# The largest weight scale found through DRAM and VectorE instead of a GpSimd reduction over partitions

**Trace summary.** How to read it: one execution, slowest core, us unless ns; L and a number is a source line. 1 busy time by engine, 2 the same in 40 slices (tenths; PEclk the granted TensorE clock), 3 DMA queues, 4 the chain that set the end, 5 groups by cost and what they waited for, 6 DMA issues and landing times.

```text
span 1555.7 us, 21345 instructions
## 1 busy us (share of the span) xinstructions
PE 1532.7 (99%) x7598; PEld 765.6 (49%) x7598; DVE 863.0 (55%) x1358; ACT 258.7 (17%) x550; POOL 430.3 (28%) x407
## 2 busy tenths in 40 slices
PE   8799999999999999999999999999999999999998
PEld 7689954444444444444444444444444444444442
DVE  6698744555464555554645555545555555464435
ACT  5578730000010101010101010101010101010110
POOL 2465454222131222221312223222222131222200
PEclk9899999999999999999999999999999999999999
DMA  6466652212121212121212121212121121120114
GB/s 187 119 180 194 155 128 60 45 41 45 34 51 24 54 30 44 40 44 34 51 24 54 30 44 41 44 34 51 24 54 30 37 47 40 38 45 19 28 54 176
DMA packets 220733, 96.09 MB, mean 62 GB/s; under 512 B 190368, under 2 KB 212640, under 8 KB 220704
## 3 DMA queue, kind: packets, MB, share of 16 engines
q10 hardware_dynamic: 171072, 50.08, 15.8%
q1 hardware_dynamic: 49632, 45.63, 9.7%
HBM read 37.49 MB, written 8.39 MB: 29 GB/s over the span
## 4 chain that ended last, share of the span: by engine, by line
PE 95%; issue 2%; DVE 1%; DMA 1%; POOL 0%; ACT 0%; ACTq 0%; DVEq 0%; POOLq 0%
PE bank L660 19%; PE bank L661 19%; PE bank L662 19%; PE bank L692 10%; PE bank L693 9%; PE bank L694 9%; PE bank L633 2%; PE bank L645 1%; PE bank L611 1%; PE bank L598 1%; PE bank L622 1%; PE bank L607 1%; PE bank L699 1%; DMA shared<-in_L_xattn_Wo_dram 0%; PE bank L698 0%
## 5 line engine op out<-in xcount | busy, mean ns | idle before, releaser
L918 DVE SCALAR_TENSOR_TENSOR acc<-bank,y_scale,acc 128x512 f32<-128x512 f32 x672 | 499.0, 750 | 595.3 <-PE bank L694 572.0
L365 POOL TENSOR_TENSOR shared<-shared 128x512 f16<-128x512 f32 x84 | 120.8, 1439 | 895.4 <-ACT shared L521 895.4
L660 PE MATMUL bank<-xT,w_even 128*128 128x512 f16 x704 | 266.8, 379 | 1.0 <-DMA w_even<-w_nat 1.0
L662 PE MATMUL bank<-xT,w_even 128*128 128x512 f16 x704 | 266.8, 379 | 0.0
L661 PE MATMUL bank<-xT,w_even 128*128 128x512 f16 x704 | 266.8, 379 | 0.0
L692 PE MATMUL bank<-shared 128*128 128x512 f16 x672 | 255.2, 380 | 0.1
L660 PE MATMUL bank<-xT,shared 128*128 128x512 f16 x672 | 254.9, 379 | 0.0
L661 PE MATMUL bank<-xT,shared 128*128 128x512 f16 x672 | 254.7, 379 | 0.0
L662 PE MATMUL bank<-xT,shared 128*128 128x512 f16 x672 | 254.7, 379 | 0.0
L693 PE MATMUL bank<-shared 128*128 128x512 f16 x672 | 254.7, 379 | 0.0
L694 PE MATMUL bank<-shared 128*128 128x512 f16 x672 | 254.7, 379 | 0.0
(11 more groups left out here) (79 smaller groups left out, 1153.4 us busy)
## 6 DMA issues: line engine op xcount, KB each, us to landing
raw<-in_L_ffn_w_dram SPq DMA_DIRECT2D x109, 128.0 KB, 2.2
acc<-in_x_dram SPq DMA_DIRECT2D x16, 512.0 KB, 4.4
shared<-in_ctx_dram SPq DMA_DIRECT2D x16, 512.0 KB, 3.7
out_dram<-acc SPq DMA_DIRECT2D x16, 512.0 KB, 2.6
xT<-xT ACTq DMA_DIRECT2D x14, 512.0 KB, 3.9
raw<-in_L_ffn_w_dram SPq DMA_DIRECT2D x21, 256.0 KB, 3.0
shared<-w_nat ACTq DMA_TRANSPOSE x43, 4.3
w_even<-w_nat ACTq DMA_TRANSPOSE x22, 4.3
```

Of the source, the lines that this page charges most:

```text
L365: nc.gpsimd.tensor_tensor(h_lo[at[1]][:, o:o + TW], h32[t % 2], h_hi[at[1]][:, o:o + TW], ALU.subtract).then_inc(s_hlo, 1)
L660: nc.tensor.matmul(dst, w_hi, x_hi, start=(k == 0), stop=False)
L662: return nc.tensor.matmul(dst, w_lo, x_hi, start=False, stop=(k == K - 1))
L918: nc.vector.scalar_tensor_tensor(out=a, in0=y, scalar=y_scale[:, 0:1], in1=a, op0=ALU.mult, op1=ALU.add).then_inc(s_acc, 1)
```

**Timings so far.**

| what | value |
|---|---|
| time, median of 3 | 1559.31 us (1559.2 to 1560.83) |
| span of the profiled execution, first to last instruction | 1555.7 us |
| busy: PE / DVE / POOL / ACT | 1532.7 / 863.0 / 430.3 / 258.7 us |
| PE share of the chain that ended last | 95% |
| PE busy from 20 to 40 us | 18.97 of 20 us, granted clock 1.00 |
| PE busy from 40 to 60 us | 9.46 of 20 us, granted clock 0.74 |
| PE busy from 60 to 80 us | 20.00 of 20 us, granted clock 1.00 |
| issue to landing, load of one batch of x (512 KB) | 4.4 us median |
| issue to landing, store of one batch (512 KB) | 2.6 us median |
| issue to landing, first loads of scales (43 KB) | 2.6 us median |

**Task.**

```python
x = x + xattn(layernorm(x), ctx, ctx, Wq, bq, Wk, bk, Wv, bv, Wo, bo)   # x, ctx: (16, 128, 1024) f32
x = x + ffn(layernorm(x), w1, s1, w2, s2, w3, s3)

def xattn(xq, xk, xv, ...):            # projections mix the 128 rows of each batch: W @ x[b] + b[:, None]
    q, k, v = proj(Wq, bq, xq), proj(Wk, bk, xk), proj(Wv, bv, xv)
    # 8 heads are slices of 128 of the 1024 columns; scores are 128 x 128 per batch and head
    p = softmax(einsum("hbdk,hbek->hbde", qh, kh) / sqrt(128))
    return proj(Wo, bo, einsum("hbde,hbek->hbdk", p, vh))

def ffn(x, w1, s1, w2, s2, w3, s3):    # hidden = 2752, dim = 1024
    # each int32 holds a packed byte of two signed 4-bit values; a scale s goes with each group of 64
    W1, W3, W2 = dequant(w1, s1), dequant(w3, s3), dequant(w2, s2)
    return (silu(x @ W1.T) * (x @ W3.T)) @ W2.T
```

**Patch.** The reduction over the partitions is no longer an instruction of GpSimd. SyncE writes `smax` to DRAM, waits, and reads all 384 values back into every partition (into a part of `w13_even` that is not yet in use); VectorE reduces them at the head of `powers`. SyncE does this after the loads of batches 2 and 3 and before those of batch 4. `powers` goes from batch 2 to batch 3, `unpack` of the first weights from 3 to 4, their scaling from 4 to 5, the second weights from 5 to 6. On GpSimd `normalise_scales` goes from before batch 3 to behind it, and the first two splits go from batches 5 and 6 to 6 and 7.

```diff
--- before.py
+++ after.py
@@ -198,6 +198,10 @@
                 return 3 * NT - 2, 0, (3 * NT - 2) // 2
             return 3 * num(at) + m, (3 * at[1] + m) % 2, 3 * at[0] + (3 * at[1] + m) // 2
 
+        s_top = nc.dram_tensor("s_top", (P, 3), fp32, kind="Internal").ap()
+        top_row = w13_even[:, 0:6 * P].bitcast(fp32)
+        s_top_out, s_top_in = sem("s_top_out"), sem("s_top_in")
+
         w1_rows = w1.rearrange("(h c) j -> h c j", c=K)
         w3_rows = w3.rearrange("(h c) j -> h c j", c=K)
         w2_rows = w2.rearrange("(m p r) j -> p m r j", p=P, r=ROWG)
@@ -256,7 +260,15 @@
                     sp.dma_start(s2_sb[:, 2 * m:2 * m + 2, 0:ROWG], pairs[m]).then_inc(s_scales, 16)
             load_weights((0, 0), 0)
             load_weights((0, 0), 1)
-            with sp.Fori(1, B // 2) as u:
+            load_batch((1, 0))
+            load_batch((1, 1))
+
+            sp.wait_ge(s_smax, 5)
+            sp.dma_start(s_top, smax[:, :]).then_inc(s_top_out, 16)
+            sp.wait_ge(s_top_out, 16)
+            with nc.allow_non_contiguous_dma(reason="the largest scales, once"):
+                sp.dma_start(top_row, s_top.rearrange("(a p) n -> a (p n)", a=1).to_broadcast([P, 3 * P])).then_inc(s_top_in, 16)
+            with sp.Fori(2, B // 2) as u:
                 load_batch((u, 0))
                 load_batch((u, 1))
             load_weights((0, 0), 2)
@@ -375,15 +387,13 @@
             rstd_1((0, 1))
             att_step((0, 0), first=True)
             att_step((0, 1))
-            pool.wait_ge(s_smax, 5)
-            nc.gpsimd.partition_all_reduce(smax_all[:, :], smax[:, :], P, bass.bass_isa.ReduceOp.max).then_inc(s_smax_all, 1)
             att_step((1, 0))
+            att_step((1, 1))
             normalise_scales()
-            att_step((1, 1))
             att_step((2, 0))
-            att_step((2, 1), first_tile=0)
-            att_step((3, 0), first_tile=1)
-            att_step((3, 1))
+            att_step((2, 1))
+            att_step((3, 0), first_tile=0)
+            att_step((3, 1), first_tile=1)
             with pool.Fori(4, B // 2 - 1) as u:
                 att_step((u, 0))
                 att_step((u, 1))
@@ -960,6 +970,8 @@
 
             def powers():
 
+                dve.wait_ge(s_top_in, 16)
+                nc.vector.tensor_reduce(smax_all[:, :], top_row.rearrange("p (q n) -> p n q", n=3), AX.X, ALU.max).then_inc(s_smax_all, 1)
                 dve.wait_ge(s_smax_all, 1)
                 nc.vector.tensor_scalar(smax_all[:, :], smax_all[:, :], TINY, None, ALU.max).then_inc(s_pow, 1)
                 dve.wait_ge(s_pow, 1)
@@ -991,11 +1003,13 @@
 
             att_step((0, 0), first=True, between=largest_scales)
             att_step((0, 1), between=largest_scales_2)
-            att_step((1, 0), between=powers)
-            att_step((1, 1), between=lambda: unpack((0, 0), 0))
-            att_step((2, 0), between=scale_first)
-            att_step((2, 1), between=lambda: weights((0, 0), 1))
-            with dve.Fori(3, B // 2 - 1) as u:
+            att_step((1, 0), between=lambda: None)
+            att_step((1, 1), between=powers)
+            att_step((2, 0), between=lambda: unpack((0, 0), 0))
+            att_step((2, 1), between=scale_first)
+            att_step((3, 0), between=lambda: weights((0, 0), 1))
+            att_step((3, 1))
+            with dve.Fori(4, B // 2 - 1) as u:
                 att_step((u, 0))
                 att_step((u, 1))
             last = B // 2 - 1
```

**Estimate beforehand.** The prediction took TensorE to bound the kernel, so its idle time counts. Removing the hole, -12.7 us, plus 1.5 us for what is added gave -11.2 us: 1548.1 us, 8 times in 10 between 1546.0 and 1552.0.

**Outcome.** The edit hardly moved the run time (-0.33%).

| | before | after |
|---|---|---|
| time, median of 6 runs | 1559.26 us (1558.58 to 1560.83) | 1554.12 us (1552.75 to 1559.03) |
| span of the profiled execution | 1555.7 us | 1550.8 us (its own time: 1552.75 us) |

The ratio of after to before is 0.9967, with a 95% interval of 0.9955 to 0.9979: 5.1 us less, and the interval holds 3.3 to 7.0 us. The runs of after lie 6.3 us apart, those of before 2.3 us, and the profiled execution is the shortest of after; what its trace shows as lost is therefore at the low end of what the runs lose.

What follows compares the result with a forecast made beforehand.

Steps and rivals of the forecast that it cites:

- What bounds the kernel: Attention steps and feed-forward stage: both bound by TensorE, so what counts is TensorE's idle time.
- The hole and its cause: Batch 2's attention step: GpSimd's reduction, with gaps of 5.73 and 7.55 us, idles TensorE; 12.7 us can go.
- The term of 1.5 us for what is added: SyncE's round trip before batch 4's loads: VectorE held about 2 us, TensorE loses 0 to 3 us, counted 1.5.
- the strongest way to be slower: GpSimd's two gaps stay or return at its next instruction, late load adds 3 us: 1562.5 us; slower 0.02.

**Why the prediction missed.**

The forecast was 1548.1 us, 1546.0 to 1552.0; measured were 1554.12. The direction was right and the gain less than half of the 11.2 us forecast.

*What bounds the kernel* was right. TensorE works for 1532.7 us before and 1533.6 after, and what the change does to the time is what it does to TensorE's idle time in the attention steps.

*The hole and its cause* were right; a step here is from the K projection of one batch (a group of 16 matmuls) to that of the next. The forecast put the gaps of 5.73 and 7.55 us around GpSimd's reduction down to that one instruction, and 12.7 us to the hole. Its 12.7 takes one end of the step from the timeline and the other from the chain of waits, which puts the same group 0.16 us later (62.83 for 62.67 us); in the timeline alone the step is 23.28 us and the hole 12.6. With nothing but that instruction replaced in the kernel before, both gaps vanish, the step goes from 23.28 to 10.71 us, and the kernel takes 1546.89 us, 12.4 us less. This is the main cause of the measured gain, and the feed-forward stage passes a change on, as forecast: 5.1 us at the K projection of batch 4 are 4.9 us at the end of the profiled executions. The Trainium skill, GPSIMD Engine Reference, 2.1 Instruction dispatch, says that the first call to a freshly loaded GpSimd kernel pays about 6 us for loading its code, without an instruction in the profile. The trace agrees with 5.73 us ahead of the reduction, and shows a second gap of 7.55 us ahead of the ordinary operation behind it. What GpSimd does in the two gaps no run here shows; they come and go with the instruction.

*The term of 1.5 us for what is added* (SyncE's wait, store and read ahead of batch 4's loads) is the step that failed; it measured 6.0 us, as 1554.12 us against 1548.17 with wait, store and read left out. Its parts:
- The forecast had SyncE hold back batch 4's loads until about 40 us, x of batch 4 near 45 us, VectorE held about 2 us, and TensorE losing 0 to 3 us by that. The store of the maxima was sent off at 38.6 us, where the forecast had them ready at about 37, x was issued at 41.65 and there at 47.8 us, and VectorE waited 2.33 us; in that step this cost TensorE nothing: with the transposing DMA alone made an ordinary copy, VectorE waited 2.49 us just the same and the step took 10.79 us.
- What it didn't see is ScalarE's transposing DMA of batch 0, issued at 42.6 us. In the kernel before, one load of 512 KB was sent off while it ran, and it took 1.94 us to issue and 4.3 to land. Now three such loads that SyncE had held back stood around it, with the read ahead of them, and it held ScalarE's queue for 6.96 us, left ScalarE idle for 5.17 us and landed after 11.8. ScalarE could not copy V out of the bank that TensorE wanted, TensorE waited 3.39 us and came back at a granted clock of 0.63, and the step took 15.93 us instead of 10.7. With a plain copy in its place the kernel took 1549.75 us, so 4.4 of the 6.0 us are shown to hang on this DMA. With the round trip moved behind batch 5's loads, and all computed, the kernel took 1549.07.
- The read was taken for 0.2 MB like any other. It takes 5.6 us to land, and behind its issue the DMA engines move 15 to 58 GB/s for 2.5 us, but it is not the main cause: without it, and with the loads still late, the kernel took 1556.58 us.

*The remaining 1 to 2 us* have no term in the forecast. The changed kernel without any round trip took 1548.17 us, 1.3 us more than the kernel before without its reduction (1546.89), though single runs of the two overlap; with this, -12.4 + 6.0 + 1.3 gives the measured -5.1 us. The traces show a loss before the hole: in the changed kernel the K projection of batch 2 begins 2.47 us late, without the round trip 1.7 us late (30.12 us, in the kernel before 28.42), and in the other kernels built from the changed one 1 to 2.3 us. In the changed kernel x of batch 2 is in use 1.2 us later, and 16 matmuls behind it took 3.61 us instead of 2.05, at a granted clock of 0.66 from 28 to 32 us. Without the round trip these took 2.05 us, and x alone was late. Writing the loads as a loop again, on top of the moved round trip, did not take the loss away (30.25 us). Why x of batch 2 comes later is open.

*Small errors beside these:* the groups of matmuls that the forecast called scores are the K projections of the next batch. The distance between them is the length of the step all the same, so no number changed. For the strongest way to be slower, 1559.3 plus 3 us gives 1562.3 and not 1562.5 us.

*The strongest way to be slower*, gaps that stay with GpSimd, did not come; nothing in the traces of after shows them.

**What to carry to other kernels.**

A single GpSimd instruction of a kind that the kernel uses nowhere else can cost far more than its own time: look at the idle time on both sides of it. Before a wait is put into the queue that prefetches, look not only at when its loads are needed but at what other DMAs they will then stand beside; a transposing DMA issued by a compute engine held that engine's queue here, for 1.9 us without any idle time behind it when it ran nearly alone, and in the crowd for 6.96 us with 5.17 us idle, and the one-time transfer was best behind the loads that were already due. When a wait of one engine looks like the cost, change only the other suspect: here 2.5 us of waiting on VectorE cost TensorE nothing in that step.

**What the hardware showed unexpectedly.**

- The ordinary operation behind the reduction waited longer (7.55 us) than the reduction itself (5.73 us), so that GpSimd did nothing else for 13.7 us around an instruction of 0.38 us. With a copy in its place the operation behind began at 42.04 us and not at 53.38.
- A transposing DMA of 512 KB that takes 1.9 us to issue and 4.3 us to land took 4.3 to 7.0 us to issue and 11.8 to 14.8 us to land among three loads of 512 KB, while an ordinary copy of the same size among them was issued in 0.6 us and landed after 9.0. The Trainium skill, DMA: Bandwidth & Descriptors, Issuing engines are not separate DMA queues, says that transfers started by different engines run interleaved on the same 16 DMA engines, and that issuing from several saves only the time to issue, usually small beside the transfer itself. The trace agrees as far as the transfers slow each other, and differs on the size: the issue alone held ScalarE's queue for 6.96 of 11.8 us, and for 1.94 of 4.3 us in the kernel before.
- Reading one row of 1.5 KB of DRAM into all 128 partitions took 4.9 to 5.6 us in four traces, for 192 KB, more than a load of 512 KB of x took in the median (4.6 us).
- The two kernels with late loads around the transposing DMA spread over 6.3 us (6 runs) and 8.8 us (10 runs). Those with the round trip moved or left out spread over 2.2 us or less, and the one with the ordinary copy over 3.6 us, but in 4 runs each; 13 runs of the kernel before lie within 4.0 us. That the crowd makes the time uncertain is likely, not shown.
